# First attention pass: one of eight source tiles looked up by TensorE, seven gathered

### What does this kernel compute?

```python
xl = (x @ Wl).reshape(-1, H, C)                  # H = 8, C = 32
xr = (x @ Wr).reshape(-1, H, C)
e = jax.nn.leaky_relu(xl[src] + xr[dst], 0.2)    # one row per edge
logits = jnp.einsum('ehc,hc->eh', e, att)
m = jax.ops.segment_max(logits, dst, num_segments=N_NODES)
p = jnp.exp(logits - m[dst])
alpha = p / jax.ops.segment_sum(p, dst, num_segments=N_NODES)[dst]
out = jax.ops.segment_sum(alpha[:, :, None] * xl[src], dst, num_segments=N_NODES)
```

### Which lines change?

In the first attention pass the last tile of each half (`CUT` = 7) is no longer gathered. TensorE looks it up one half ahead, in two parts, one between and one behind the two column blocks of the projection; VectorE masks it; TensorE folds it straight into its block of `xt` and, after the copy to `xz`, turns it back to rows, which ScalarE puts into `xs` for the store. Gathered and looked-up tiles are stored separately. The table is cut into `pieces` at the end of every layer too; `z_ready` counts column blocks instead of halves. The plain aggregations share semaphores, cleared between them, and always fold 128 partitions of `masked`, whose last group is cleared once.

```diff
 # gather_and_aggregate
-                            done = pe.matmul(folded[:, 0:wide], fold[0:parts_of(g), :], masked[0:parts_of(g), g, :],
+                            done = pe.matmul(folded[:, 0:wide], fold[:, :], masked[:, g, :],
...
 # first attention pass, SyncE
+                    def far_sources(j, h):
+                        for k in range(2):
+                            sp.dma_start(srcb[:, h, k, :], src_rows[k, bass.ds(j * CHUNKS + (h * HALF + CUT), 1), :
+                                                                    ].to_broadcast([P, P])).then_inc(src_loaded[h], 16)
                     def keep(j, h):
                         sp.wait_ge(gathered[h], group_gathered(j, h))
-                        sp.dma_start(xs_dram[:, bass.ds((j * CHUNKS + h * HALF) * D, HALF * D)], xs[:, h, :]
+                        sp.dma_start(xs_dram[:, bass.ds((j * CHUNKS + h * HALF) * D, CUT * D)], xs[:, h, 0:CUT * D]
                                      ).then_inc(xs_stored[h], 16)
+                    def keep_far(j, h):
+                        sp.wait_ge(s["far_out"], 2 * j + (h + 1))
+                        sp.dma_start(xs_dram[:, bass.ds((j * CHUNKS + (h * HALF + CUT)) * D, D)], xs[:, h, far_cols]
+                                     ).then_inc(far_stored[h], 16)
...
                             keep(j, h)
                             sp.wait_ge(s["xt_ready"], 2 * j + (h + 1))
+                            far_sources(j + 1, h)
                             windows(j + 1, h)
+                            keep_far(j, h)
 # GpSimd
-                            for u in range(HALF):
+                            for u in range(CUT):
                                 pool.indirect_dma_start(
...
 # ScalarE
+                    def far_rows_out(j, h, first):
+                        act.wait_ge(s["far_ready"], 2 * j + (h + 1))
+                        if not first:
+                            act.wait_ge(far_stored[h], 16 * j)
+                        act.activation(xs[:, h, far_cols], found[:, 0:D], ACT.Copy).then_inc(s["far_out"], 1)
...
                             turned_out(j, h)
+                            far_rows_out(j, h, first)
                             if h == 0 and not first:
                                 logits_out(j - 1)
                             if more:
                                 next_indices(j, h)
                             relu(j, h)
 # VectorE
+                    def mask(j, h):
+                        lanes_of(j, h)
+                        for g in range(GROUPS):
+                            if g % STRIPS == 0:
+                                dve.wait_ge(s["found_ready"], 4 * j + (2 * h + g // STRIPS + 1))
+                            at = P * (g % STRIPS)
+                            done = dve.scalar_tensor_tensor(
+                                masked[0:parts_of(g), g, :], srcb[0:parts_of(g), h, 1, :], block_of[0:parts_of(g), g:g + 1],
+                                found[0:parts_of(g), at:at + P], ALU.is_equal, ALU.mult)
+                            if g in (STRIPS - 1, GROUPS - 1):
+                                done.then_inc(s["masked_ready"], 1)
...
                         spread(j, 1)
+                        mask(j, 1)
                         leaky(j, 0)
...
                             spread(j + 1, 0)
+                            mask(j + 1, 0)
                         leaky(j, 1)
 # TensorE
+                    def find(j, h, part, after=None):
+                        if part:
+                            pe.wait_ge(s["masked_ready"], 4 * j + (2 * h + 2))
+                        else:
+                            pe.wait_ge(s["lanes_ready"], 2 * j + (h + 1))
+                            if after is not None:
+                                pe.wait_ge(s["far_out"], 2 * after[0] + (after[1] + 1))
+                        for g in range(STRIPS * part, min(STRIPS * part + STRIPS, GROUPS)):
+                            at = P * (g % STRIPS)
+                            for q in range(3):
+                                last = pe.matmul(found[0:parts_of(g), at:at + P], pieces[:, q, P * g:P * g + parts_of(g)],
+                                                 lane_hot[:, h, :], start=(q == 0), stop=(q == 2))
+                        last.then_inc(s["found_ready"], 1)
+                    def fold_blocks(j, h):
+                        pe.wait_ge(s["masked_ready"], 4 * j + (2 * h + 3))
+                        for g in range(GROUPS):
+                            last = pe.matmul(xt[far_rows, h, far_at], fold[:, :], masked[:, g, :],
+                                             start=(g == 0), stop=(g == GROUPS - 1))
                         last.then_inc(s["xt_ready"], 1)
+                    def turn_back(j, h):
                         pe.wait_ge(s["xt_out"], 2 * j + (h + 3))
+                        pe.matmul(found[:, 0:D], xz[far_rows, far_at], ident[far_rows, far_rows], start=True, stop=True
+                                  ).then_inc(s["far_ready"], 1)
...
-                    with pe.Fori(1, TPC) as j:
-                        turn(j, 0)
-                        score(j - 1, 1)
-                        project(j, 0)
-                        turn(j, 1)
-                        score(j, 0)
-                        project(j, 1)
+                    def half(j, h, before, after):
+                        turn(j, h)
+                        fold_blocks(j, h)
+                        if before is not None:
+                            score(*before)
+                        turn_back(j, h)
+                        project(j, h, 0)
+                        if after is not None:
+                            find(*after, 0, (j, h))
+                        project(j, h, 1)
+                        if after is not None:
+                            find(*after, 1)
+                    with pe.Fori(1, TPC - 1) as j:
+                        half(j, 0, (j - 1, 1), (j, 1))
+                        half(j, 1, (j, 0), (j + 1, 0))
...
 # end of every layer
                         dve.sem_inc(s["y_ready"], 1)
+                        cut_pieces(dve, step)
```

More of the change, by code:

```diff
@@ L121, in build @@
         fold = sb(top, "fold", [P, D])
+        pieces = sb(top, "pieces", [NP5, 3, NT5 * D], BF16)
         loads = Count(sem("constant_loads"))
@@ L132, in link, with cut_pieces, parts_of @@
             eng.wait_ge(chain.sem, chain.by(instruction))
+        def cut_pieces(dve, one_by_one):
+            left = h_sb
+            for q in range(3):
+                got = pieces[:, q, :].rearrange("p (t d) -> p t d", d=D)
+                one_by_one(dve, dve.tensor_copy(got, left[:, :, :]))
+                if q < 2:
+                    one_by_one(dve, dve.tensor_tensor(tmp[:, :, :], left[:, :, :], got, ALU.subtract))
+                    left = tmp
+        def parts_of(g):
+            return D * min(STRIPS, NT5 - STRIPS * g)
         def layer_norm(dve, act_steps, scale=None):
@@ L671, in build @@
         sums = sb(rec_stack, "sums", [D, 2, WIN])
-        pieces = sb(rec_stack, "pieces", [NP5, 3, NT5 * D], BF16)
         def window_starts(eng, bases, j, h):
@@ L719, in _ @@
                     if stage != 0:
[L720 to L726, removed]
+                        cut_pieces(dve, link)
                 @block.scalar
@@ L1100, in _ @@
                     half(TPC - 1, 1, None)
+        idx_ready = sem("g_idx_ready")
+        lanes_ready = sem("g_lanes_ready")
+        found_ready = sem("g_found_ready")
+        masked_ready = sem("g_masked_ready")
+        folded_ready = sem("g_folded_ready")
+        turned_ready = sem("g_turned_ready")
+        rows_ready = sem("g_rows_ready")
+        rows_out = sem("g_rows_out")
+        hot_ready = sem("g_hot_ready")
+        part_ready = sem("g_part_ready")
+        part_added = sem("g_part_added")
+        g_src_loaded = [sem(f"g_src_loaded{h}") for h in range(2)]
         def gather_and_aggregate(stage):
@@ L1117, in gather_and_aggregate @@
                 rows = ps(st, f"rows{stage}", [P, 512])
-                idx_ready = sem(f"idx_ready{stage}")
-                src_loaded = [sem(f"src_loaded{stage}{h}") for h in range(2)]
                 gathered = [sem(f"gathered{stage}{h}") for h in range(2)]
[L1121 to L1130, removed]
                 def next_half(j, h):
                     return (j, 1) if h == 0 else (j + 1, 0)
-                def parts_of(g):
-                    return D * min(STRIPS, NT5 - STRIPS * g)
                 @block.sync
@@ L1145, in load @@
                                              "(o t) e -> o (t e)", o=1).to_broadcast([P, wide])
-                                         ).then_inc(src_loaded[h], 16)
+                                         ).then_inc(g_src_loaded[h], 16)
                     for h in range(2):
@@ L1265, in _ @@
                     link(dve, dve.memset(sums[:, :, :], 0.0))
+                    link(dve, dve.memset(masked[:, GROUPS - 1, :], 0.0))
```

(98 more changed lines are left out.)

### What did one profiled run look like?

The page is one execution under the profiler, slowest core; times in us unless marked ns, Lnnn a source line. Parts: engine busy times, 40 slices in busy tenths (PEclk is TensorE's granted clock), DMA queues, the critical chain, the costliest instruction groups (busy, mean ns, idle before and its releaser), DMA issues. The chain is left out here.

```text
span 10401.6 us, 219166 instructions
## 1 busy us (share of the span) xinstructions
PE 7562.5 (73%) x59621; PEld 5576.5 (54%) x59621; DVE 6687.9 (64%) x15137; ACT 2779.6 (27%) x9073; POOL 6975.4 (67%) x7472
## 2 busy tenths in 40 slices
PE   6888887998999956899555556865553885555487
PEld 6888874665333334666433335753332774333377
DVE  8999986776999967677433338833335882333686
ACT  0122210102666610000022223422222441222242
POOL 1777775775666610577477777957775995777596
PEclk9555558998656568899777778977776996777798
DMA  1111112112333310111133330013332002333100
GB/s 11 11 12 12 11 11 60 28 28 43 77 76 77 77 61 0 24 29 28 40 89 88 89 81 19 26 50 88 88 86 57 26 25 66 90 88 88 38 26 21
DMA packets 892213, 506.08 MB, mean 49 GB/s; under 512 B 601959, under 2 KB 837537, under 8 KB 891136
## 3 DMA queue, kind: packets, MB, share of 16 engines
q1 hardware_dynamic: 714658, 421.91, 14.9%
q0 software_dynamic: 170336, 83.53, 6.0%
q10 hardware_dynamic: 7166, 0.08, 0.2%
HBM read 437.13 MB, written 66.85 MB: 48 GB/s over the span
## 5 line engine op out<-in xcount | busy, mean ns | idle before, releaser
L1500 POOL DMA_INDIRECT xs<-node_table,idx x2448 | 2376.3, 971 | 1076.7 <-issue 777.7
L1162 POOL DMA_INDIRECT xs<-node_table,idx x1224 | 1237.3, 1011 | 1022.4 <-ACT idx L1172 616.7
L1562 DVE SCALAR_TENSOR_TENSOR act_z<-z,act_z 128x1024 f32<-128x1024 f32 x612 | 721.0, 1220 | 1738.8 <-ACT act_z L1528 1738.8
L1607 PE MATMUL xt<-ident,xs 128*32 128x128 f32 x4896 | 539.2, 390 | 1556.8 <-DMA xs<-node_table,idx 1349.0
L1793 POOL TENSOR_TENSOR peak<-alpha,xs_again 128x256 f32<-128x256 f32 x2142 | 1520.9, 745 | 221.5 <-ACT alpha L1814 215.1
L1858 PE MATMUL acc<-peak 128*128 128x128 f32 x9792 | 1314.1, 287 | 219.9 <-DVE sums L1880 186.9
L1607 PEld LDWEIGHTS xt<-ident,xs 128*32 128x32 f32 x4896 | 418.5, 155 | 1803.3 <-issue 1602.1
L1858 PEld LDWEIGHTS acc<-peak 128*128 128x128 f32 x9792 | 1198.6, 192 | 331.2 <-DVE sums L1880 297.4
L530 POOL DMA_INDIRECT records_by_destination<-recd_in,row_in x800 | 975.7, 1220 | 346.0 <-issue 228.9
L977 POOL DMA_INDIRECT messages_by_source<-m_msgs,m_rows x816 | 795.6, 975 | 426.5 <-issue 246.4
L1880 DVE TENSOR_TENSOR sums<-sums,acc 128x256 f32 x2448 | 880.1, 414 | 251.6 <-PE acc L1858 248.7
(11 more groups left out here) (267 smaller groups left out, 13046.9 us busy)
## 6 DMA issues: line engine op xcount, KB each, us to landing
locb<-loc_rows SPq DMA_DIRECT2D x306, 512.0 KB
xs<-node_table,idx POOLq DMA_INDIRECT x3672
m_locb<-loc_rows SPq DMA_DIRECT2D x102, 512.0 KB
xwin<-node_table SPq DMA_DIRECT2D x2448, 16.0 KB
gathered<-xs SPq DMA_DIRECT2D x306, 128.0 KB
xs_again<-gathered SPq DMA_DIRECT2D x306, 128.0 KB, 2.1
srcb<-src_rows SPq DMA_DIRECT2D x408, 64.0 KB, 2.8
c_sent_in<-messages_by_source SPq DMA_DIRECT2D x4, 3366.0 KB, 22.1
```

What stands on the lines that cost most here:

```text
L1162: pool.indirect_dma_start(out=xs[:, h, D * u:D * u + D], out_offset=None, in_=htab, in_offset=bass.IndirectOffsetOnAxis(ap=idx[:, h, u:u + ...
L1500: pool.indirect_dma_start(out=xs[:, h, D * u:D * u + D], out_offset=None, in_=htab, in_offset=bass.IndirectOffsetOnAxis(ap=idx[:, h, u:u + ...
L1562: last = dve.scalar_tensor_tensor(act_z[:, k, :, :], z[:, k, :, :], 0.2, act_z[:, k, :, :], ALU.mult, ALU.add)
L1607: pe.matmul(xt[2 * D * q:2 * D * q + D, h, cols], xs[:, h, D * v:D * v + D], ident[:, :], start=True, stop=True)
```

### How long did it take before?

| | before |
|---|---|
| median of 3 runs | 10390.65 us (10385.63 to 10395.07) |
| the profiled execution, its time | 10403.44 us |
| the profiled execution, its span | 10401.6 us |
| busy: PE, DVE, ACT, POOL | 7562.5, 6687.9, 2779.6, 6975.4 us |
| mean granted TensorE clock | 0.777 of full |

### What was expected?

GpSimd issuing gathers was taken to bound the first attention pass, nearly tied with the ring. At 9.35 us a half, 306 x 0.93 = 285 us off, less some 15 us of added costs, gave 10,120 us, range 10,020 to 10,290.

### Did it help?

The edit saved 3.6% of the run time.

The changed kernel takes 10021.3 us (median; 10015.9 to 10023.8), the kernel before 10390.9 us (10385.6 to 10395.1): ratio 0.9644, 95% interval 0.963 to 0.9659, 370 us less. The forecast was 10,120 us; the measured time lies just inside the lower edge of its range.

What follows compares the result with a forecast made beforehand.

Steps and rivals of the forecast that it cites:

- GpSimd issuing gathers bounds the pass: First attention pass: GpSimd's gathers set the pace at 1.29 us each, 10.3 us per half of eight, 9.03 for seven.
- TensorE and VectorE are well under half busy there: First attention pass before the change: both engines were taken to have idle time that the added work fits into.
- Beside the lookup a gather may take 1.34 us: First attention pass: VectorE's masking may slow gathers to the earlier aggregation stage's 1.34 us, giving 9.4 us for seven.
- The ring of lookup, mask, leaky, score and projection: First attention pass: closed chain of steps, 9.3 us per half at the earlier clock, nearer 8.4 if TensorE is granted more.
- Halving the times of 256 columns: Added work per half at 128 columns: lookup 1.3, mask 1.5, fold 1.7 us, half of about 2.6, 2.9, 3.4.
- 9.35 us a half, 0.93 less, 285 us off: First attention pass, three layers: each of 306 halves takes 9.35 us, 0.93 less, so 285 us off in all.
- About 6 us to spare ahead of the next indices: First attention pass: transposition, fold and row copy now precede the next indices, with about 6 us to spare.
- Some 15 us for cutting the table, a barrier and the first lookup: Cost set against the gain: cutting the table once per layer, one more barrier and the first lookup, some 15 us.

### Why was the prediction right in direction and short in size?

The main cause of the gain is that GpSimd issues one gather less per half (a half is eight tiles of 128 edges; the three layers have 306). It set the pace of the first attention pass before and, with seven gathers, still does. With the gather taken out and nothing in its place the kernel took 9988.9 us, 398 us less than before; with an eighth gather into an unread tile put back into the changed kernel, lookup and all, it took 10397.0 us, 10 us above the kernel before. In the pass before, GpSimd was busy with gathers for 74% of the time and paused some 0.30 us between two, while the DMA engines were at 36%. The Trainium skill's page "Perfetto Trace Analysis", in "What 'DMA-bound' means", says that where the issuing engine's track is solid DMA slices, these are the making of descriptors and not the moving of data. The trace agrees as far as it goes: the DMA engines had room; what GpSimd does inside a gather no row shows.

- **GpSimd issuing gathers bounds the pass, at 1.29 us each.** Right. Seven at that pace are 9.03 us; the median half measured 9.05. That they meet so closely is partly chance: with seven gathers and no lookup the median half is 8.86 us, and the lookup adds 0.19.
- **TensorE and VectorE are well under half busy there.** Wrong for TensorE: it was busy for 53% of the pass, VectorE for 32%.
- **Beside the lookup a gather may take 1.34 us, as in the aggregation stage.** Wrong. In the changed pass it took 978 ns busy against 971 before, with the same gap of about 0.30 us. The 1.34 us of the aggregation were no property of the gather: TensorE has no idle gap in that stage and sets its pace: 8.05 us for six gathers, which at 1.28 us would need 7.7. The extra time lies in the last gather of each half, 1316 ns in the mean, while the other five take 945 to 957. With the fold alone made 0.11 us shorter that last gather took 1219 ns, and the mean of all dropped by 19.
- **The ring of lookup, mask, leaky, score and projection takes 9.3 us at the clock of before, nearer 8.4 if more is granted: nearly a tie with the gathers.** The ring (each step waits for the one ahead of it, and the last lets the next half's first begin) is real, and the second figure is about its size: with six gathers in place of seven the half stopped at 8.53 us, with TensorE's clock granted at 0.99. The step that failed was to go on with a value near the first. In the changed kernel the pass is granted 0.96, the 2.4 GHz level for nearly all of it, against 0.77 before, so the ring stays below the 9.05 us of the gathers. No run held the clock at the old level, so the 9.3 us stay an estimate. That the 8.4 us came so near is partly luck: in the turn measured with six gathers, score took 1.08 us where 1.8 had been read at the lower clock, but lookup 1.62 and not 1.3, and the second part of the mask 0.85 and not 0.7. Halving the times of 256 columns was too low: at 128 columns a product of the lookup took 220 ns (273 at 256), a step of the mask 343 (475), a product of the fold 286 (379).
- **9.35 us a half, 0.93 less, 285 us off.** This is the mis-sized term: 1.16 us less per half (10.21 to 9.05), and 356 us off in the three passes.
- **About 6 us to spare ahead of the next indices.** It was less, and at seven gathers it was enough. From the copy of a half's indices to its first gather there were 4.8 us before (median of the halves behind the third of a pass), 2.9 in the changed kernel, and 0.8 with six gathers, where no half of any of the three had less. The wait for indices inside the passes grew from 42 to 81 us at seven gathers, most of it at the starts of the passes (the next point), but to 385 us at six.
- **Some 15 us for cutting the table, a barrier and the first lookup.** The cut costs nothing visible: from GpSimd's last product of layer one's second pass to its first gather of layer two there are 73.7 us before and 73.2 after. The start of a pass did cost: the third half, the first to use a buffer again, starts 12 to 15 us late instead of 5, about 27 us in three layers. That was offset elsewhere (the last section). The lookup's whole price, start included, is 52 us at seven gathers: against the kernel with seven gathers and no lookup, the gathers themselves took 26 us more (979 ns in the mean, not 966) and the waits for indices 40, while GpSimd's own gaps took 14 less. Why a gather took 13 ns more was not tried.
- **Not foreseen: 22 us in the plain aggregations.** The diff also folds 128 partitions there instead of 32 in the last group, and the prediction gave this no time. Alone it took 22.8 us out of these stages and 17 us off the kernel's median.

### What carries over to other kernels?

A pass that goes at one engine's issue rate gains most of the issue time of what is taken away (here 356 of the 408 us that the missing gather gave by itself in the passes), as long as what replaces it closes no ring longer than the rest; sum the ring at the clock that the busier engine will be granted, and look for the margin (here 0.5 us in 9.05). A duration borrowed from another stage must first be shown to be that stage's own pace: a mean of 1.34 us for a gather was the pace of another engine. Nor does half the columns mean half the time. And a harmless-looking change of shape in a shared helper is part of the change: ask which engine sets the pace where it runs.

### What did the runs show of the hardware?

With seven or eight gathers a half, one gather in 112 of a pass (14 halves of eight, 16 of seven) is preceded by a longer gap. First before, then after:

```profile
7195.69 0.95 POOL L1500 DMA_INDIRECT xs<-node_table,idx  x1 [0.30 <-issue]
7199.79 0.95 POOL L1500 DMA_INDIRECT xs<-node_table,idx  x1 [3.15 <-issue]
```

```profile
7070.56 0.95 POOL L1537 DMA_INDIRECT xs<-node_table,idx  x1 [0.30 <-issue]
7073.50 1.31 POOL L1537 DMA_INDIRECT xs<-node_table,idx  x1 [1.99 <-issue]
```

Before, 21 such gaps lasted 1.95 to 4.45 us, 66 us in all; after, 18 of them 1.90 to 2.12 us, 36 us in all; with seven gathers and no lookup 18 of them 1.84 to 3.89 us, 48 us in all. With six gathers, where GpSimd waits for indices in most halves, the gap at these places is the usual 0.30 us. Against the kernel before, fewer and shorter gaps gave about 30 us, which is about what the late starts of the passes took. What makes the gap, and why its length varies, was not tried.

In the aggregations a chain of seven accumulating matmul groups, of which the last used 32 partitions instead of 128, took 3.30 us; with all seven at 128 partitions it took 3.19 us. More rows were faster by 0.11 us; what the narrow group makes TensorE do was not tried.
